# Arguments and products of a tile computed in the next tile's period, the map added in place, and row sums on TensorE

## Chip, cores and metric

The kernel runs on one core of a Trainium2 chip. The time is the device time of one execution in microseconds (us). The profile names the engines PE (TensorE), PEld (its weight loads), DVE (VectorE), ACT (ScalarE), POOL (GpSimd) and SP (SyncE, which here only issues DMAs).

## The reference

The input x is 16 images of 1024 channels of 64x64, in f32. Two layers follow one another, each as x + f(groupnorm(x)) with 32 groups.

```
layer 0: pool to 16x16, 8-head attention, upsample to 64x64, 1x1 projection, batch norm
layer 1, for each group of 32 channels (gx is the normalised x):
  x_h, x_w  = row means and column means of gx
  gated     = gx * sigmoid(w1 x_h + b1) * sigmoid(w1 x_w + b1);  x1 = groupnorm(gated)
  x2        = 1x1 conv of a depthwise 3x3 conv of gx
  wts       = softmax(mean x1) . x2 + softmax(mean x2) . x1
  freq      = mean over frequencies of |rfft2(gx)|, resized to 64x64, times a channel weight + bias
  out       = gx * sigmoid(wts + freq)
```

## The kernel before

The first 2100 us compute layer 0 up to its 16x16 maps, and store them as three bf16 parts. The rest is one loop over 128 tiles of 128 channels (4 groups, 4096 pixels), and only that part is changed. Every engine has an instruction list of its own in which a function `period(i, u)` works on tile i and on the front of tile i + 1; the functions inside it are the order of the work, written out by hand, and semaphores named after steps ("add3", "gated") tie the engines together. The Fori loops run two periods a turn.

A tile's stages before the change, with the engine and the line:

- **Front.** PE upsamples the 16x16 map a quarter at a time into PSUM (`up`, L1356 to L1358), between the four row transforms of the tile before. DVE adds each quarter to x, which SP has loaded into XS (L405), and writes the sum in another row order into X[u] (`add_low`, L976). DVE sums the rows of all 4096 pixels (L981), POOL the columns (two halves L495, five folding steps L501), ACT the squares (L588). PE sums over the group (`stats`, L1366), DVE and POOL make mean and 1/std (L991 to L1008, L504), and DVE normalises X[u] in place in one instruction (L1010).
- **Gate.** DVE joins row and column sums (L1017), PE multiplies by w1 (L1370), ACT takes one tanh for both (L593), DVE multiplies by the column gate (L1063) and by the row gate with a sum (L1068); ACT sums the squares of the result (L599).
- **Turn.** PE transposes X[u] in six fills (L1382); ACT copies each out of PSUM (L616, L618, and the pads L624, L625).
- **Spectrum.** PE's four row transforms (L1408) into PSUM pairs 1 and 2, copied out by ACT (L630); `nyquist`, and four column transforms (L1438) whose squares ACT writes (L652) and DVE adds (L1112); square roots on ACT (L636), sums on DVE (L1120).
- **Weights.** DVE's small steps from the gate's sums to one weight per channel (L1083 to L1097) with POOL's power (L491); PE's 15 shifted products (`weight_map`, L1454), a constant (L1396), the group sum (L1447), and the frequency map (L1461, L1467).
- **Back.** Both maps go through DRAM to change their layout (SP: L410 out, L419 back in four parts). PE forms the arguments a quarter at a time (`arguments`, L1489), ACT takes tanh (`back`, L681), DVE multiplies by X[u] (`multiply`, L1144); in the next period ACT halves the product and adds the mean (`add_mean`, L687), and SP stores it (L426).

The back stage ends each period: PE issues `arguments` after the last fill of the next tile, and the next `row_transform` 0 and 1 wait for the third and fourth tanh (L1404).

## Time and profile before

| | before |
|---|---|
| median of 3 runs (lowest, highest) | 9064.26 us (9059.12, 9073.19) |
| the profiled execution | 9067.82 us |
| its span, first to last instruction | 9066.0 us |
| busy, share of the span: PE / DVE / ACT / POOL | 78% / 70% / 59% / 17% |
| mean granted TensorE clock | 0.808 of full |

Starts are us from the span's beginning. An instruction that waits for data shows the wait as idle time before it, with what ended it. An instruction that has been started and is held up inside its engine shows a longer duration instead. Matmuls overlap, so the start of the next instruction says more than a row's length. A row "x16" merges 16 instructions.

### The profile page before, as it was taken

What the parts mean: (1) busy time and instruction counts of PE and PEld (TensorE: products, weight loads), DVE (VectorE), ACT (ScalarE), POOL (GpSimd) and SP (SyncE); (2) the same over time, 40 slices, a digit from 0 to 9 for tenths busy, and PEclk for the clock granted to TensorE, in tenths of its full rate; (3) what the DMA queues carried; (4) which work ended last, traced back from release to release, by engine and by line L of the source; (5) the groups of instructions that cost most, each with busy time, mean ns of one, the idle gap of its engine ahead of it and who ended that gap; (6) DMA issues with size and microseconds to landing.
All of it is one profiled execution on the core that took longest, in us unless ns stands there. A gap on an engine that the chain in (4) does not pass through costs nothing.

```text
span 9066.0 us, 133747 instructions
## 1 busy us (share of the span) xinstructions
PE 7070.6 (78%) x43910; PEld 5587.3 (62%) x43910; DVE 6304.8 (70%) x8715; ACT 5310.6 (59%) x6631; POOL 1558.1 (17%) x1194
## 2 busy tenths in 40 slices
PE   4777777776888788887888878888788888888887
PEld 3555555534666666666666666666666666666665
DVE  6666666567777777777777777777777777777776
ACT  4333333303666666666666666666666666666666
POOL 0000000012222222222222222222222222222221
PEclk7666666678888888888888888888888888888888
DMA  6333333234222222222222222222222222222222
GB/s 251 148 148 148 148 147 144 79 78 110 94 97 86 88 86 89 102 86 88 86 89 102 86 88 86 88 99 91 88 86 86 97 94 87 88 86 92 98 88 74
DMA packets 557431, 928.79 MB, mean 102 GB/s; under 512 B 423408, under 2 KB 457168, under 8 KB 524624
## 3 DMA queue, kind: packets, MB, share of 16 engines
q1 hardware_dynamic: 557280, 928.24, 28.7%
q8 instruction: 22, 0.36, 0.0%
q0 software_dynamic: 112, 0.05, 0.0%
q14 instruction: 17, 0.14, 0.0%
HBM read 614.67 MB, written 313.52 MB: 102 GB/s over the span
## 4 chain that ended last, share of the span: by engine, by line
issue 39%; PE 26%; POOL 16%; DVE 10%; ACT 3%; DMA 3%; SPq 2%; DVEq 0%; POOLq 0%; ACTq 0%
POOL arena L501 8%; POOL arena L495 7%; PE pair L1382 4%; PE pair L1408 4%; DVE arena L763 3%; PE pair L1489 3%; PE pair L1224 3%; DMA arena<-map_turn 2%; PE pair L1266 2%; PE pair L1270 2%; PE pair L1256 2%; PE pair L1245 1%; SPq L419 1%; PE pair L1229 1%; DVE arena L806 1%
## 5 line engine op out<-in xcount | busy, mean ns | idle before, releaser
L1382 PE MATMUL pair<-turn,arena 128*128 128x164 f32 x8192 | 1385.9, 324 | 297.9 <-ACT arena L618 297.9
L1382 PEld LDWEIGHTS pair<-turn,arena 128*128 128x128 f32 x8192 | 1262.9, 205 | 329.4 <-ACT arena L618 329.4
L1408 PEld LDWEIGHTS pair<-dft_row,arena 128*128 128x128 f32 x8192 | 1213.6, 235 | 204.4 <-ACT arena L681 186.9
L1408 PE MATMUL pair<-dft_row,arena 128*128 128x128 f32 x8192 | 1298.4, 324 | 2.6 <-ACT arena L625 1.5
L1489 PE MATMUL pair<-arena,argw 32*128 32x512 f32 x2048 | 743.3, 1108 | 632.4 <-DMA arena<-map_turn 524.9
L1144 DVE SCALAR_TENSOR_TENSOR arena<-arena 128x1024 f32<-128x1024 f32 x512 | 623.5, 1279 | 712.3 <-ACT arena L681 712.3
L976 DVE TENSOR_TENSOR arena<-arena,pair 128x1024 f32<-128x1024 f32 x512 | 624.2, 1219 | 520.8 <-PE pair L1358 509.6
L1438 PE MATMUL pair<-arena,dft_col 64*128 64x256 f32 (+1 forms) x8192 | 936.7, 378 | 0.0
L491 POOL TENSOR_TENSOR arena<-arena 128x1 f32<-128x1 f32 x127 | 69.6, 548 | 4726.2 <-DVE arena L1086 4726.2
L1489 PEld LDWEIGHTS pair<-arena,argw 32*128 32x128 f32 x2048 | 225.4, 304 | 980.7 <-DMA arena<-map_turn 556.6
L588 ACT ACTIVATE arena<-arena 128x4096 bf16<-128x4096 f32 x128 | 463.2, 3619 | 601.7 <-DVE arena L976 601.7
L1438 PEld LDWEIGHTS pair<-arena,dft_col 64*128 64x128 f32 x8192 | 771.4, 187 | 71.8
L501 POOL TENSOR_TENSOR arena<-arena 128x1024 f32<-128x1024 f32 (+4 forms) x640 | 749.8, 1172 | 50.2
L630 ACT ACTIVATE arena<-pair 128x1024 f32<-128x1024 f32 x512 | 522.9, 1022 | 401.2 <-PE pair L1408 400.0
L495 POOL TENSOR_TENSOR arena<-arena 128x1024 f32<-128x1024 f32 x256 | 604.2, 2360 | 524.6 <-DVE arena L976 524.6
L616 ACT ACTIVATE arena<-pair 128x216 f32<-128x216 f32 (+1 forms) x768 | 254.1, 331 | 587.1 <-PE pair L1382 587.1
L618 ACT ACTIVATE arena<-pair 128x768 f32<-128x768 f32 (+1 forms) x768 | 587.6, 768 | 0.0
L687 ACT ACTIVATE arena<-arena 128x1024 f32<-128x1024 f32 x512 | 585.0, 1143 | 0.0
L652 ACT ACTIVATE arena<-pair 128x1024 f32<-128x1024 f32 x512 | 522.2, 1020 | 101.7 <-PE pair L1438 86.9
L1063 DVE TENSOR_TENSOR arena<-arena 128x4096 f32<-128x4096 f32 x128 | 566.5, 4426 | 15.4
L981 DVE TENSOR_REDUCE arena<-arena 128x64 f32<-128x4096 f32 x128 | 565.7, 4420 | 4.4
L681 ACT ACTIVATE arena<-pair,half 128x1024 f32<-128x1024 f32 x512 | 542.7, 1113 | 42.9 <-PE pair L1489 41.3
(215 smaller groups left out, 12474.5 us busy)
## 6 DMA issues: line engine op xcount, KB each, us to landing
arena<-in_x SPq DMA_DIRECT2D x256, 2048.0 KB, 7.7
out<-arena SPq DMA_DIRECT2D x512, 512.0 KB, 2.6
arena<-low SPq DMA_DIRECT2D x768, 68.0 KB, 2.1
low<-arena SPq DMA_DIRECT2D x96, 256.0 KB, 2.8
map_turn<-arena SPq DMA_DIRECT2D x256, 64.0 KB, 1.6
arena<-map_turn SPq DMA_DIRECT2D x1024, 16.0 KB
arena<-in_w_qkv_t SPq DMA_DIRECT2D x1, 3072.0 KB, 12.3
low<-arena SPq DMA_DIRECT2D x96, 32.0 KB, 2.7
```

The costliest lines, as they stand in the source:

```text
L495: pool.tensor_tensor(TR[:, 1024 * s:1024 * s + 1024].rearrange("p (h w) -> p h w", w=64), rows[:, 0, :, s], rows[:, 1, :, s], op=ALU.add). ...
L501: pool.tensor_tensor(dst, TR[:, 0:n], TR[:, n:2 * n], op=ALU.add).then_inc(pool_front.done(f"col{k}"), 1)
L618: act.activation(XT[:, :, c0:c0 + n, :].rearrange("p q (a h) e -> p a h q e", h=m), src[:, :, :, 0:P].rearrange("p a h (q e) -> p a h q e" ...
L687: act.activation(SIG[r], SIG[r], ACT.Identity, bias=MEAN[u], scale=0.5).then_inc(scalar_back.done(f"mean{q}"), 1)
L976: dve.tensor_tensor(natural_rows(X[u], q), XS[:, s].rearrange("p (h w) -> p h w", w=64), pair[0][:, :].rearrange("p (h w) -> p h w", w=64) ...
L981: dve.tensor_reduce(RC[:, 0:64], X[u].rearrange("p (h w) -> p h w", h=64), axis=AX.X, op=ALU.add).then_inc(vector_front.done("rows"), 1)
L1063: dve.tensor_tensor(ggrid, grid, SHW[u][:, 64:128].unsqueeze(1).to_broadcast([P, 64, 64]), op=ALU.mult).then_inc(vector_gate.done("t1"), 1)
L1144: dve.scalar_tensor_tensor(SIG[r].rearrange("p (h w) -> p h w", w=64), SIG[r].rearrange("p (h w) -> p h w", w=64), PAR[u][:, 9:10], natura ...
L1382: ins = mm(at_, X[u][:, (c0 + c) * P:(c0 + c + 1) * P], turn[:, :], start=True, stop=True)
L1408: ins = mm(bank[2 + 2 * (k % 2) + c // 4][:, (c % 4) * P:(c % 4 + 1) * P], data, dft_row[:, :], start=True, stop=True)
L1438: ins = mm(dst[:, :, low_:32], dft_col[s, w], AH[s, 8 * k:8 * k + 8, t, 0:32 - low_], start=(low_ == 0), stop=(low_ == 1))
L1489: ins = mm(bank[2 * ARG_PAIRS[q] + e][:, :], argw[s, :], ROWS[s, q // 2, :], start=True, stop=True)
```

## The change

- **Arguments and products.** Tile i's `arguments`, tanh and `multiply` move from the end of period i into period i + 1, behind its row transforms. `add_mean` moves from ACT to DVE's end of that period, and SP's stores behind the map transfers.
- **Front.** DVE adds the map in place in XS, by an instruction that also sums the quarter (an accumulator). POOL sums columns from XS. ACT squares each quarter as it is added. `stats` accumulates four matmuls. Normalising reads XS and writes X[u], in four quarters. So XS is free for the next load only after the last quarter.
- **Gate.** The column gate comes first, from POOL's sums; its product is four quarters, put between the four adds of the next period. The row sums are taken from the row transform's zero frequencies by eight matmuls with a selection matrix (`rsel`), so DVE's reduction of 4096 pixels goes. Row gate, its product and the squares follow in that period.
- **Order and PSUM.** Fills and column transforms turn through three PSUM pairs rather than two. Column transform 0 waits for ACT's copy of the nyquist products, 1 and 2 for tanh 2 and 3 of the tile before, 3 for ACT's square 0. On DVE, `weights`, `constant` and `weight_map` move behind the squares; PE's `constant` waits for the last step of `weights`, PE's `column_gate` for `column_sums`. ACT's `gate_stats`, a Square over all 4096 pixels, waits for the row gate's product, and now stands ahead of the four spectrum squares. The frequency map's copy moves from DVE to ACT.

The core of the diff, in the order SP, POOL, ACT, DVE, PE:

```diff
             def load_x(i):
                 if begun(i - 1):
-                    sp.wait_ge(vector_front.sem, vector_front.at(i - 1, "add3"))
+                    sp.wait_ge(vector_front.sem, vector_front.at(i - 1, "gx2"))
+                    sp.wait_ge(pool_front.sem, pool_front.at(i - 1, "half1"))
...
                 map_out(i, 0)
+                map_in(i, 0)
+                map_out(i, 1)
+                map_in(i, 1)
                 if begun(i - 1):
                     for q in range(4):
                         store_quarter(i - 1, q)
-                map_in(i, 0)
-                map_out(i, 1)
-                map_in(i, 1)
...
             def columns(i):
...
+                    pool.tensor_tensor(TR[:, 1024 * s:1024 * s + 1024], XS[:, 2048 * s:2048 * s + 1024],
+                                       XS[:, 2048 * s + 1024:2048 * s + 2048], op=ALU.add).then_inc(pool_front.done(f"half{s}"), 1)
...
+            def period(i, u, new=True):
+                if new:
+                    columns(i + 1)
+                    front_root(i + 1, 1 - u)
+                gate_root(i)
...
+            def front(i, u, q):
...
+                act.activation(JUNK[:, 1024 * q:1024 * q + 1024], XS[:, 1024 * q:1024 * q + 1024],
+                               ACT.Square, accum_out=PAR[u][:, 17 + 2 * q:18 + 2 * q]).then_inc(scalar_front.done(f"sq{q}"), 1)
...
             def period(i, u, new=True):
-                gate_stats(i)
-                gate_softmax(i)
+                back = begun(i - 1)
                 for k in range(4):
                     rows_done(i, k)
+                    if k == 0:
+                        gate_softmax(i)
+                    if new:
+                        front(i + 1, 1 - u, k)
+                if back:
+                    sigmoid(i - 1, 0)
+                    sigmoid(i - 1, 1)
+                gate_rows(i, u)
+                if back:
+                    sigmoid(i - 1, 2)
+                    sigmoid(i - 1, 3)
+                nyquist(i)
+                gate_stats(i, new)
+                for k in range(4):
+                    squares(i, k)
                 if new:
-                    front(i + 1, 1 - u)
-                spectrum(i, u, new)
+                    gate_columns(i + 1, 1 - u)
+                root(i, 0)
+                root(i, 1)
                 group_sums(i)
                 if new:
-                    turned(i + 1, i)
+                    turned(i + 1, 1 - u, i)
                 else:
                     frequencies(i)
-                back(i)
...
+            def add_low(i, u, q):
...
+                dve.scalar_tensor_tensor(XS[:, s], XS[:, s], 1.0, pair[0][:, :], op0=ALU.mult, op1=ALU.add,
+                                         accum_out=PAR[u][:, 16 + 2 * q:17 + 2 * q]).then_inc(vector_front.done(f"add{q}"), 1)
...
-                dve.tensor_scalar(X[u], X[u], par[:, 6:7], par[:, 7:8], ALU.mult, ALU.add).then_inc(vector_front.done("gx"), 1)
+                for q in (0, 3, 1, 2):
+                    dve.tensor_scalar(natural_rows(X[u], q), XS[:, q * 1024:q * 1024 + 1024].rearrange("p (h w) -> p h w", w=64),
+                                      par[:, 6:7], par[:, 7:8], ALU.mult, ALU.add).then_inc(vector_front.done(f"gx{q}"), 1)
...
+            def gate_columns(i, u, q):
+                if q == 0:
+                    dve.wait_ge(scalar_gate.sem, scalar_gate.at(i, "sigc"))
...
-                dve.tensor_tensor(ggrid, grid, SHW[u][:, 64:128].unsqueeze(1).to_broadcast([P, 64, 64]),
-                                  op=ALU.mult).then_inc(vector_gate.done("t1"), 1)
+                s = slice(16 * q, 16 * q + 16)
+                dve.tensor_tensor(ggrid[:, s], grid[:, s], SHW[u][:, 64:128].unsqueeze(1).to_broadcast([P, 16, 64]),
+                                  op=ALU.mult).then_inc(vector_gate.done(f"t1{q}"), 1)
...
+            def row_sums(i):
+                dve.wait_ge(tensor_gate.sem, tensor_gate.at(i, "rows"))
+                dve.tensor_copy(RS, bank[7][:, 256:320]).then_inc(vector_gate.done("rows"), 1)
...
+            def period(i, u, new=True):
+                back = begun(i - 1)
+                largest(i)
                 for q in range(4):
+                    if new:
+                        add_low(i + 1, 1 - u, q)
+                    gate_columns(i, u, q)
+                row_sums(i)
+                if back:
+                    multiply(i - 1, 1 - u, 0)
+                    multiply(i - 1, 1 - u, 1)
+                gate_rows(i, u)
                 if new:
-                    add_low(i + 1, 1 - u, range(2))
-                weights(i)
-                if new:
-                    add_low(i + 1, 1 - u, range(2, 4))
-                    sums(i + 1, 1 - u)
-                constant(i)
-                weight_map(i)
+                    variance(i + 1, 1 - u)
+                gate_small(i)
+                if back:
+                    multiply(i - 1, 1 - u, 2)
+                    multiply(i - 1, 1 - u, 3)
                 nyquist(i)
                 squares(i, 0)
                 squares(i, 1)
                 if new:
-                    variance(i + 1, 1 - u)
                     normalise(i + 1, 1 - u)
-                    gate_input(i + 1, 1 - u)
                 squares(i, 2)
                 squares(i, 3)
+                weights(i)
+                constant(i)
+                weight_map(i)
                 if new:
-                    filter_mean(i + 1, 1 - u)
+                    column_sums(i + 1, 1 - u)
                 frequency_sum(i, 0)
                 frequency_sum(i, 1)
                 if new:
-                    gate_columns(i + 1, 1 - u)
-                frequency_map(i)
+                    filter_mean(i + 1, 1 - u)
+                if back:
+                    for q in range(4):
+                        add_mean(i - 1, 1 - u, q)
                 if new:
                     logits(i + 1)
-                    gate_rows(i + 1, 1 - u)
-                    gate_small(i + 1)
-                multiply(i, u)
...
+            def row_sums(i):
...
+                for t in (E_COS, O_COS):
+                    for g in range(NG):
+                        ins = mm(bank[7][32 * g:32 * g + 32, 256:320], AH[:, :, t, 0], rsel[:, (2 * g + t) * 64:(2 * g + t + 1) * 64],
+                                 start=(t == E_COS), stop=(t == O_COS))
+                ins.then_inc(tensor_gate.done("rows"), 1)
...
             def period(i, u, n, new=True):
...
                 for k in range(4):
                     row_transform(i, k)
                     if new:
                         up(i + 1, 1 - u, k)
+                if back:
+                    arguments(i - 1, 0)
+                row_sums(i)
+                if back:
+                    arguments(i - 1, 1)
+                row_gate(i)
+                if back:
+                    arguments(i - 1, 2)
+                    arguments(i - 1, 3)
+                if new:
+                    stats(i + 1, 1 - u)
+                nyquist(i)
                 weight_map(i)
+                for k in range(4):
+                    column_transform(i, k)
                 constant(i)
-                nyquist(i)
-                for k in range(4):
-                    column_transform(i, k, new)
-                    if new and k == 1:
-                        stats(i + 1, 1 - u)
+                if new:
+                    column_gate(i + 1)
                 group_sum(i)
                 if new:
-                    gate(i + 1, 1 - u)
-                    for k in range(3):
-                        turn_fill(i + 1, 1 - u, k)
-                    pointwise(i + 1)
+                    turn_fill(i + 1, 1 - u, 0)
+                    turn_fill(i + 1, 1 - u, 1)
                 frequency_turn(i)
                 if new:
+                    turn_fill(i + 1, 1 - u, 2)
                     turn_fill(i + 1, 1 - u, 3)
                 frequency_map(i)
                 if new:
+                    pointwise(i + 1)
                     turn_fill(i + 1, 1 - u, 4)
+                    turn_fill(i + 1, 1 - u, 5)
                     logits(i + 1)
-                    turn_fill(i + 1, 1 - u, 5)
-                arguments(i, new)
```

## Rows read from the trace of the kernel before

**Rows 1.** The page, busy time of the engines.

```profile
PE 7070.6 (78%) x43910; PEld 5587.3 (62%) x43910; DVE 6304.8 (70%) x8715; ACT 5310.6 (59%) x6631; POOL 1558.1 (17%) x1194
```

**Rows 2.** One line's instructions over the whole span: ns min/median/max, first and last start (L1017).

```profile
L1017 DVE TENSOR_SCALAR arena<-arena x128: 337/341/345, 2135.1 to 8987.8; 128x128 f32<-128x128 f32 x128
```

**Rows 3.** Timeline, PE, one period: start us, us, line, count, idle before.

```profile
5019.85 2.00 PE L1408 MATMUL pair<-dft_row,arena 128*128 128x128 f32 x16
...
5036.08 1.92 PE L1447 MATMUL pair<-arena 128*32 128x512 f32 x16
5038.94 0.49 PE L1370 MATMUL pair<-arena,w1bd 128*128 128x128 f32 x2 [0.94 <-DVE arena L1017]
5039.27 3.50 PE L1382 MATMUL pair<-turn,arena 128*128 128x164 f32 x24
...
5051.51 1.89 PE L1382 MATMUL pair<-turn,arena 128*128 128x164 f32 x12
...
5058.20 3.79 PE L1489 MATMUL pair<-arena,argw 32*128 32x512 f32 x12 [4.02 <-DMA arena<-map_turn]
...
5064.86 3.78 PE L1408 MATMUL pair<-dft_row,arena 128*128 128x128 f32 x16
```

**Rows 4.** Windows: stretch, length, busy time of engines, PEclk, DMA share, GB/s.

```profile
5054.20:5058.20 4.00, 0.00 (x0) 0.00 (x1) 3.01 (x6) 1.10 (x5) 0.00 (x0) 0.82 0.13 30
...
5064.90:5068.60 3.70, 3.70 (x20) 3.64 (x19) 2.81 (x3) 3.63 (x2) 0.00 (x0) 0.50 0.00 0
```

**Rows 5.** Timeline, one DVE instruction beside POOL, and the same one in the last tile.

```profile
5019.65 2.35 POOL L495 TENSOR_TENSOR arena<-arena 128x1024 f32<-128x1024 f32 x1
5019.79 2.23 DVE L1089 TENSOR_TENSOR arena<-arena 128x1 f32<-128x1 f32 x1 [0.66 <-POOL arena L491]
...
9018.56 0.16 DVE L1089 TENSOR_TENSOR arena<-arena 128x1 f32<-128x1 f32 x1 [0.35 <-POOL arena L512]
```

**Rows 6.** DVE lines over the whole span: ns min/median/max.

```profile
L976 DVE TENSOR_TENSOR arena<-arena,pair x512: 1212/1220/1223, 2115.5 to 8974.0; 128x1024 f32<-128x1024 f32 x171
L981 DVE TENSOR_REDUCE arena<-arena x128: 4419/4420/4421, 2123.8 to 8975.3; 128x64 f32<-128x4096 f32 x128
L1010 DVE TENSOR_SCALAR arena<-arena x128: 2411/2412/2417, 2132.7 to 8985.5; 128x4096 f32<-128x4096 f32 x128
L1063 DVE TENSOR_TENSOR arena<-arena x128: 4425/4426/4427, 2137.3 to 8994.1; 128x4096 f32<-128x4096 f32 x128
L1068 DVE SCALAR_TENSOR_TENSOR arena<-arena x128: 4417/4418/4422, 2142.0 to 9001.5; 128x4096 f32<-128x4096 f32 x128
L1112 DVE TENSOR_TENSOR arena<-arena x512: 677/684/948, 2175.5 to 9035.6; 128x512 f32<-128x512 f32 x171
```

**Rows 7.** Groups by shape, POOL, 5000 to 5400 us: busy us, mean ns, idle.

```profile
L501 POOL TENSOR_TENSOR arena<-arena 128x1024 f32<-128x1024 f32 x7 | 16.6, 2365 | 0.5
L501 POOL TENSOR_TENSOR arena<-arena 128x512 f32<-128x512 f32 x7 | 8.9, 1273 | 0.5
L501 POOL TENSOR_TENSOR arena<-arena 128x256 f32<-128x256 f32 x7 | 7.9, 1126 | 0.6
```

**Rows 8.** Timeline, DVE's four products, and ACT's last pad, square sums, one spectrum square.

```profile
5062.83 4.87 DVE L1144 SCALAR_TENSOR_TENSOR arena<-arena 128x1024 f32<-128x1024 f32 x4 [5.55 <-ACT arena L681]
...
5055.15 0.19 ACT L625 ACTIVATE arena<-pair 64x36 f32<-64x36 f32 x1
5065.99 3.60 ACT L599 ACTIVATE arena<-arena 128x4096 bf16<-128x4096 f32 x1
5085.21 1.03 ACT L652 ACTIVATE arena<-pair 128x1024 f32<-128x1024 f32 x1 [0.67 <-PE pair L1438]
```

**Rows 9.** Timeline, last tile: the weights' first and last step on DVE.

```profile
9017.67 0.16 DVE L1083 SCALAR_TENSOR_TENSOR arena<-arena 128x1 f32<-128x1 f32 x1 [2.09 <-ACT arena L599]
...
9019.34 0.22 DVE L1097 SCALAR_TENSOR_TENSOR arena<-colw,arena 128x1 f32<-128x1 f32 x1
```

**Rows 10.** The page, DMA issues: count, KB each, median us to landing.

```profile
arena<-in_x SPq DMA_DIRECT2D x256, 2048.0 KB, 7.7
```

More of the change, by code:

```diff
@@ L249, in build @@
         SIG = [carve(1024) for _ in range(4)]
-        TR = carve(2048)
         JUNK = carve(PIX, BF16)
         ROWS = carve(1024).rearrange("r (p x) -> r p x", p=2)
-        RC = carve(P)
-        CATS = [carve(P) for _ in range(2)]
+        TR = carve(2048)
+        RC = carve(64)
+        RS = carve(64)
+        CS = carve(64)
+        MEAN = carve(1)
         FRL = carve(GC)
@@ L259, in build @@
         PAR = [carve(32) for _ in range(2)]
-        MEAN = [carve(1) for _ in range(2)]
         SM = carve(64)
@@ L306, in build @@
         vector_front = steps("vector_front", [f"add{q}" for q in range(4)]
-                   + ["rows", "total", "mean", "msq", "var", "shift", "std", "offset", "r64", "gx", "cat"])
-        scalar_front = steps("scalar_front", ["sq"])
+                             + ["mean", "msq", "var", "shift", "std", "r64", "offset"] + [f"gx{q}" for q in (0, 3, 1, 2)])
+        scalar_front = steps("scalar_front", [f"sq{q}" for q in range(4)])
         pool_front = steps("pool_front", ["half0", "half1"] + [f"col{k}" for k in range(5)] + ["rstd"])
@@ L622, in turned @@
                         frequencies(before)
+                    if k == 3:
+                        if before is not None:
+                            frequency_map(before)
+                        else:
+                            gate_columns(i, u)
                 edge = bank[2][:, TURN + P:2 * TURN].rearrange("p (t g) -> p t g", g=NG)
@@ L636, in root, with nyquist @@
                 act.activation(part_, part_, ACT.Sqrt).then_inc(scalar_spectrum.done(f"root{s}"), 1)
[L638 removed]
+            def nyquist(i):
                 act.wait_ge(tensor_spectrum.sem, tensor_spectrum.at(i, "nyq"))
@@ L670, in frequencies @@
                     act.wait_ge(tensor_back.sem, tensor_back.at(i - 1, "fmap"))
-                act.activation(TS, bank[4][:, 0:128], ACT.Copy).then_inc(scalar_spectrum.done("fm"), 1)
-            def back(i):
-                for q in range(4):
-                    act.wait_ge(tensor_back.sem, tensor_back.at(i, f"arg{q}"))
-                    r = ARG_ROWS[q]
-                    if begun(i - 1):
-                        act.wait_ge(stored[r], 16 * (i))
-                    rows = SIG[r].rearrange("p (h w) -> p h w", w=W)
-                    act.activation(rows if r < 2 else rows[:, ::-1, :], pair[ARG_PAIRS[q]][:, :].rearrange("p (h w) -> p h w", w=W),
-                                   ACT.Tanh, bias=half[:, 1:2], scale=0.5).then_inc(scalar_back.done(f"sig{q}"), 1)
@@ new lines, in sigmoid @@
+            def sigmoid(i, q):
+                act.wait_ge(tensor_back.sem, tensor_back.at(i, f"arg{q}"))
+                r = ARG_ROWS[q]
+                if begun(i - 1):
+                    act.wait_ge(stored[r], 16 * (i))
+                rows = SIG[r].rearrange("p (h w) -> p h w", w=W)
+                act.activation(rows if r < 2 else rows[:, ::-1, :], pair[1 + q % 2][:, :].rearrange("p (h w) -> p h w", w=W),
+                               ACT.Tanh, bias=half[:, 1:2], scale=0.5).then_inc(scalar_back.done(f"sig{q}"), 1)
@@ L1148, in period, with multiply @@
[L1148 to L1157 removed]
+            def multiply(i, u, q):
+                if q == 0:
+                    if begun(i - 1):
+                        dve.wait_ge(vector_out.sem, vector_out.at(i - 1, "mean3"))
+                    dve.tensor_copy(MEAN, PAR[u][:, 2:3]).then_inc(vector_back.done("mean"), 1)
+                dve.wait_ge(scalar_back.sem, scalar_back.at(i, f"sig{q}"))
+                r = ARG_ROWS[q]
+                dve.scalar_tensor_tensor(SIG[r].rearrange("p (h w) -> p h w", w=64),
+                                         SIG[r].rearrange("p (h w) -> p h w", w=64), PAR[u][:, 9:10], natural_rows(X[u], r),
+                                         op0=ALU.add, op1=ALU.mult).then_inc(vector_back.done(f"mul{q}"), 1)
@@ L1196, in _ @@
             period(NT - 1, 1, new=False)
+            for q in range(4):
+                multiply(NT - 1, 1, q)
+            for q in range(4):
+                add_mean(NT - 1, 1, q)
         @block.tensor
@@ L1526, in _ @@
             stats(0, 0)
-            gate(0, 0)
+            column_gate(0)
+            for k in range(4):
+                turn_fill(0, 0, k)
             pointwise(0)
+            turn_fill(0, 0, 4)
+            turn_fill(0, 0, 5)
             logits(0)
-            for k in range(len(TURN_FILLS)):
-                turn_fill(0, 0, k)
             period(0, 0, 0)
@@ L1538, in _ @@
             period(NT - 1, 1, 0, new=False)
+            for q in range(4):
+                arguments(NT - 1, q, last=True)
 def laid_out(inputs):
```

358 lines of the change are left out of this document (171 added, 187 removed).

## Prediction

> **What bounds the kernel now.** I read the page first: no engine is full, PE has 78% and DVE 70% of the span [rows 1], so a tile's period is a chain of waits, not a throughput. One line that runs once a tile gives its length: 128 starts from 2135.1 to 8987.8 are (8987.8 - 2135.1) / 127 = 53.96 us a tile [rows 2]. PE's timeline shows where PE stands still: 4.02 us before `arguments`, for the map that comes back from DRAM. That wait and the arguments themselves (5058.20 to 5064.86) are 10.7 us at the end of each period [rows 3]. That is what the change hides. The stretch behind it is slow too: with PE idle the granted clock fell, and the row transform ran at 0.50 [rows 4], 1.2 of 2.4 GHz, 3.78 us instead of 2.00 [rows 3].
>
> The second thing to see is POOL. One DVE step on a single element per partition lasts 2.23 us while a POOL addition is under way, and 0.16 in the last tile, where POOL has none [rows 5]. It ended at 5022.02, so it was let go at 5021.86, and POOL's addition shut DVE out for some 2.1 us. The other way round, POOL's fold of 256 lasts 1.13 where its wider folds (2.37, 1.27) lead one to expect 0.7 [rows 7]: DVE's two-input adds are begun ahead of it there. DVE's reduction, which reads one SBUF tensor, lay under the same POOL steps in every tile and shows 4419 to 4421 ns [rows 6]: one SBUF input doesn't wait. Most of POOL's column steps lie beside it. The change removes it, and what DVE does there instead has two SBUF inputs: quarter gates, products and the row gate.
>
> **The new period, from row transform 0 to the next.** All durations are of the one profiled execution, 9067.82 us, 3.6 above the median of the runs.
>
> *To the row gate.* A row transform is 2.0 [rows 3], so the first map quarter is in PSUM at about 2.4. An add that reads PSUM is 1.22 [rows 6]; with a sum beside it, not in the trace, I take 1.3 (between 1.22 and 1.36). A quarter of the column gate's product is 4.43 / 4 and a start-up, 1.2 [rows 6]. Four of each and a small step: 10.3, so DVE would be through at 12.7. POOL's first half sum is released by the second add; the quarter product that DVE has already begun holds it off, then it holds off the third product by 0.8: 13.5. The second half sum waits for the fourth product and takes the port to 15.6. Only then come two products, 1.2 each since four take 4.87 [rows 8], and a step of 0.2: 18.2. The row gate waits for that step, and in that gap POOL's first fold (1024 wide, as long as a half sum: 2.37 [rows 7]) goes in: 20.3. The row gate is 4.42 [rows 6]: 24.8. Unknown is who wins between two products. Either they run as a pair, as here, since they overlap in rows 8 (4.87 is less than four times 1.28), or POOL's first fold goes between them and the next (1.27 [rows 7]) ahead of the row gate: 26.1. I take the pair, and keep the other.
>
> *To the column gate.* ACT's squares of 4096 stand ahead of the spectrum squares and wait for the row gate: 3.7. Then a spectrum square 1.0 [rows 8], two DVE adds of them 1.6 [rows 6], normalising in quarters 0.5 + 4 x 0.7 (a quarter of 2.41 and a start-up [rows 6]), two more adds 1.3, the weights 1.9 (9017.67 to 9019.56 [rows 9]), then a PE product, two DVE steps and the column sums, 1.3 by an estimate from the steps of 0.2 in rows 9 and PE's gate product of 0.5 [rows 3]. Sum 14.1: PE's column gate is at 38.9. PE's fourth column transform ends some 7 us before that; `constant` waits for the weights, and group sum and fills are queued behind it.
>
> *To the next row transform.* In PE's order: gate 0.3, group sum 1.9, four fills of 1.75 (24 matmuls of 3.50 are two), three small products 1.4 (an estimate), 10.6; from the fifth fill to ACT's last pad 3.8 (5051.51 to 5055.34) [rows 3, 8]. 14.4 at the full clock. PE was nearly idle for 6 us, longer than the 4.0 after which rows 4 show 0.50. That costs between nothing and 3.6 (group sum and one fill at half rate); I take 2.0, near the 1.8 that the row transform lost.
>
> **Sum:** 24.8 + 14.1 + 16.4 = 55.3 us, against 53.96: +1.34 x 127 = +170. The first part takes 10 more than before, the tail gives back 9. The two ends differ by about -3: the first tile has no row gate ahead of its fills (-7, from the 4.4 and part of the other 4.4 in rows 6), the last tile's back is not overlapped and has four half-adds more (+4). 9064.3 + 170 - 3 = 9231; I say 9230.
>
> **Costed at nothing.** The eight row-sum matmuls (at most the group sum's 1.9 [rows 3], as many instructions with wider operands) and three more stats lie on PE while DVE waits for POOL. ACT loses four adds of the mean; they go to DVE's end of the period, where DVE waits for PE's fills. ACT's quarter squares and the table load that moves to the softmax lie under DVE's adds; uncovered, they would delay the third and fourth row transform. On SP, x's load now waits for the last normalised quarter, about 34, and takes 7.7 [rows 10]; it is wanted at 2.4 of the next period, some 15 later. Behind that wait stands the weight map's transfer, whose data come at 38.6. The stores go behind the map reloads and are wanted by a tanh 13 into the next period. The map's way through DRAM, for which PE idled 4.02, now has four row transforms to land. POOL's power for the weights is queued behind the folds, which end by 28; it is wanted at 35.
>
> **A rule weighed.** The rows show the lock for a TENSOR_TENSOR, not for SCALAR_TENSOR_TENSOR, of which products and row gate are made; in the trace before they never meet POOL. The Trainium skill, page "SBUF — State Buffer", section "Who interferes with whom", says that any VectorE instruction with two SBUF inputs excludes a GpSimd instruction that reads SBUF, that whichever starts first keeps the port to its end, and that the other fully blocks. By that rule the sum is the one above; by the TENSOR_TENSOR row alone it is the first rival.
>
> **Rivals.**
> 1. *Faster: the lock does not reach the products.* They then start with the first tanh, about 14.7, and the row gate ends at 21.8: period 52.3, 127 x -1.66 - 3 = -214, 8850. With PE's clock kept as well, 50.3 and 8600. For it: no product met POOL before. Against it: two SBUF inputs, as the step that waited. It decides if products last 1.28 beside POOL. Chance 0.28.
> 2. *Slightly faster or level: the lock holds, the clock does not fall* at the column gate: 53.3, 8975. The clock did stay up in part of a 4 us gap, 0.82 [rows 4]; the gap here is longer. Chance 0.14, of which 0.04 within 0.2% (18 us), about what a measurement of this kernel can tell from no change, and 0.01 slower.
> 3. *Slower still: the normalising quarters run at one element per cycle.* They write every second row, two of them backwards, where the old one wrote 4096 in a row at 2.41; at the rate of 4.43 for 4096, four cost 2.4 more, on the path: 57.7, 9535. For it: the new access pattern. Against it: a short inner run of 64 is all that changes. Chance 0.10.
>
> That the change would not do what it says I leave out: the arguments do leave the end of the period, and the reduction does go.
>
> **Numbers.** Forecast 0.48, its own range 9110 (clock loss near nothing in part of the periods) to 9400 (fold between the products, 56.6). Slower by over 0.2%: 0.48 + 0.10 + 0.01 = 0.59; within: 0.04; faster: 0.28 + 0.09 = 0.37. The 8-in-10 range goes from 8800, which leaves out the part of rival 1 with the clock kept (0.11), to 9540, which leaves out the worst of rival 3.
>
> **What would show it.** Right: products or the third quarter gate lasting 2 us or more, POOL's second half sum and first fold next to them; the row gate ending near 25; PE idle about 6 us ahead of `constant` and a granted clock near 0.5 in group sum and fills; starts of a once-a-tile line 55 apart. Wrong: products at 1.28 throughout, a row gate that ends by 22, normalising quarters of 1.28, or a row transform that waits for the map or for a store.

## The result and the profile after

The changed kernel takes 9416.8 us (median of 4 runs, 9400.3 to 9434.6) against 9068.7 for the kernel before in the same session: a ratio of 1.038, 95% interval 1.0352 to 1.0409. It is slower, and by twice what the forecast of 9230 said.

The page's busy line, beside [rows 1]: DVE has 250 us more, and POOL 1020 more, though its work is what it was: the column sums and two powers a tile.

```profile
PE 7491.5 (80%) x46982; PEld 5851.7 (62%) x46982; DVE 6556.1 (70%) x10635; ACT 4926.0 (52%) x7143; POOL 2580.2 (27%) x1194
```

Over the whole span, the line that answers to [rows 2], and the group sum's matmul (ns min/median/max, first and last start):

```profile
L1095 DVE TENSOR_SCALAR arena<-arena x128: 185/190/193, 2176.0 to 9359.9; 128x64 f32<-128x64 f32 x128
L1516 PE MATMUL pair<-arena x2048: 593/1061/1062, 2209.5 to 9392.8; 128*32 128x512 f32 x187
```

A tile takes (9359.9 - 2176.0) / 127 = 56.57 us, against 53.96. 127 times the difference is 331 of the 355 us by which the two profiled executions differ (9421.4 and 9066.0 of span). Most of the rest has nothing to do with the change: a memset at the end of the first layer, which is the same in both kernels, starts at 2124.1 here instead of 2104.1 in the kernel before, and at 2102.8 again in one of the runs below (no_fold).

Now one period, in the three parts of the prediction. The timeline of DVE and POOL up to the end of the row gate (start us, duration us, engine, line, ..., idle before); the row transform of this period starts at 5002.27:

```profile
5010.84 2.25 DVE L1101 TENSOR_TENSOR arena<-arena 128x1024 f32<-128x1024 f32 x1
...
5014.72 3.26 POOL L502 TENSOR_TENSOR arena<-arena 128x1024 f32<-128x1024 f32 x1 [2.71 <-DVE arena L1012]
5016.85 2.21 DVE L1185 SCALAR_TENSOR_TENSOR arena<-arena 128x1024 f32<-128x1024 f32 x1 [0.89 <-ACT arena L712]
5018.06 3.22 POOL L508 TENSOR_TENSOR arena<-arena 128x1024 f32<-128x1024 f32 x1
5018.99 3.38 DVE L1185 SCALAR_TENSOR_TENSOR arena<-arena 128x1024 f32<-128x1024 f32 x1
5022.29 1.26 DVE L1115 TENSOR_SCALAR arena<-arena 128x64 f32<-128x64 f32 x1
5023.57 0.73 POOL L508 TENSOR_TENSOR arena<-arena 128x256 f32<-128x256 f32 x1
5023.58 5.00 DVE L1117 SCALAR_TENSOR_TENSOR arena<-arena 128x4096 f32<-128x4096 f32 x1
```

Read ends, not starts. POOL's half sum ends at 5017.98; the first product, begun at 5016.85, ends 1.08 later. POOL's fold, begun at 5018.06, ends at 5021.28, 2.2 after that product; the second product, begun at 5018.99, ends 1.09 after the fold. Of two such instructions the one that began first is worked to its end while the other engine's waits, so each row holds a wait and then its own work. From the first product to the step of the row gate (L1115) this comes out as turns, one instruction each, since each engine's next instruction begins, and waits, while the other's is worked. At the row gate it need not. The gate and POOL's fold of 256 columns begin within 0.01 us of each other in 126 tiles. In 53 of them the fold goes first, as above. In 73 the gate goes first, right behind the step, as in the period that begins at 4889.59:

```profile
4910.78 4.43 DVE L1117 SCALAR_TENSOR_TENSOR arena<-arena 128x4096 f32<-128x4096 f32 x1
4910.78 5.02 POOL L508 TENSOR_TENSOR arena<-arena 128x256 f32<-128x256 f32 x1
```

So the row gate ends 25.6 us behind the row transform in those 73 periods and 26.2 in the 53. The same DVE lines in the last tile, where POOL has no sums left:

```profile
9371.54 1.28 DVE L1185 SCALAR_TENSOR_TENSOR arena<-arena 128x1024 f32<-128x1024 f32 x1 [0.31 <-ACT arena L712]
9374.34 0.19 DVE L1115 TENSOR_SCALAR arena<-arena 128x64 f32<-128x64 f32 x1
9374.56 4.43 DVE L1117 SCALAR_TENSOR_TENSOR arena<-arena 128x4096 f32<-128x4096 f32 x1
```

PE's timeline of the same period, and windows over it (stretch, length, busy time of PE, PEld, DVE, ACT, POOL, then PEclk, DMA share, GB/s): the three parts of the prediction first, then the stretch of the group sum.

```profile
5002.27 2.05 PE L1480 MATMUL pair<-dft_row,arena 128*128 128x128 f32 x16 [1.28 <-ACT arena L655]
...
5022.68 5.92 PE L1523 MATMUL pair<-shifts,arena 128*128 128x128 f32 x30
5041.30 0.58 PE L1470 MATMUL pair<-arena,group_cols 128*128 128x1 f32 x2 [5.70 <-DVE arena L1143]
5042.87 0.69 PE L1444 MATMUL pair<-arena,w1bd 128*128 128x64 f32 x2 [0.98 <-DVE arena L1083]
5043.49 3.64 PE L1516 MATMUL pair<-arena 128*32 128x512 f32 x16
...
5059.45 2.05 PE L1480 MATMUL pair<-dft_row,arena 128*128 128x128 f32 x16 [1.28 <-ACT arena L655]
```

```profile
5002.27:5028.51 26.24, 24.37 (x168) 19.69 (x168) 22.64 (x21) 14.58 (x22) 16.76 (x6) 0.80 0.29 98
5028.51:5042.87 14.36, 7.67 (x67) 6.60 (x66) 11.03 (x33) 7.47 (x6) 1.76 (x4) 0.82 0.23 78
5042.87:5059.45 16.58, 15.30 (x96) 12.10 (x96) 7.54 (x20) 11.07 (x21) 0.00 (x0) 0.84 0.19 72
...
5041.30:5047.10 5.80, 4.81 (x21) 1.64 (x21) 1.42 (x4) 3.47 (x4) 0.00 (x0) 0.50 0.69 291
```

26.2, 14.4 and 16.6 us, where 24.8, 14.1 and 16.4 were forecast; over all tiles but the first and last the means are 25.9, 14.4 and 16.4. PE stands idle for 5.70 us ahead of `constant`, and the group sum then runs at a granted clock of 0.50, 1.2 of 2.4 GHz: 3.64 us instead of 1.92 [rows 3]. The wait for the map through DRAM is gone, as the change means it to be.

### The profile page after: what moved, and what is told of

Its sections match the earlier page's. It is cut to its first block, busy times and chain, and to the rows that moved or that the text cites. A ratio compares the mean times of both kernels' runs of the same rounds, so it can differ in the third digit from the quotient of the medians.

```text
span 9421.4 us, 143212 instructions
## 1 busy us (share of the span) xinstructions
PE 7491.5 (80%) x46982; PEld 5851.7 (62%) x46982; DVE 6556.1 (70%) x10635; ACT 4926.0 (52%) x7143; POOL 2580.2 (27%) x1194
## 4 chain that ended last, share of the span: by engine, by line
PE 36%; DVE 30%; issue 25%; ACT 6%; POOL 1%; DVEq 1%; ACTq 0%; SPq 0%; DMA 0%; POOLq 0%
PE pair L1439 12%; DVE arena L1185 6%; DVE arena L1012 5%; PE pair L1516 5%; DVE arena L803 3%; PE pair L1281 3%; PE pair L1480 3%; DVE arena L1101 3%; DVE arena L1039 2%; ACT arena L683 2%; DVE arena L1158 2%; PE pair L1323 2%; PE pair L1327 2%; DVE arena L1115 2%; PE pair L1313 1%
## 5 line engine op out<-in xcount | busy, mean ns | idle before, releaser
L508 POOL TENSOR_TENSOR arena<-arena 128x1024 f32<-128x1024 f32 (+4 forms) x640 | 1469.7, 2296 | 50.2
L1185 DVE SCALAR_TENSOR_TENSOR arena<-arena 128x1024 f32<-128x1024 f32 x512 | 1030.2, 2051 | 124.8 <-ACT arena L712 124.8
L1012 DVE SCALAR_TENSOR_TENSOR arena<-arena,pair 128x1024 f32<-128x1024 f32 x512 | 668.5, 1306 | 470.6 <-PE pair L1410 459.4
L1101 DVE TENSOR_TENSOR arena<-arena 128x1024 f32<-128x1024 f32 x512 | 756.6, 1478 | 17.0
L606 ACT ACTIVATE arena<-arena 128x1024 bf16<-128x1024 f32 x512 | 538.0, 1051 | 388.2 <-DVE arena L1012 388.2
L1523 PE MATMUL pair<-shifts,arena 128*128 128x128 f32 x3840 | 702.1, 366 | 0.0
L1523 PEld LDWEIGHTS pair<-shifts,arena 128*128 128x128 f32 x3840 | 677.7, 278 | 8.2
L660 ACT ACTIVATE arena<-pair 128x1024 f32<-128x1024 f32 x512 | 519.9, 1016 | 275.5 <-PE pair L1480 275.5
L1166 DVE TENSOR_REDUCE arena<-arena 128x32 f32<-128x1056 f32 x256 | 308.8, 1248 | 459.3 <-ACT arena L666 459.3
L1117 DVE SCALAR_TENSOR_TENSOR arena<-arena 128x4096 f32<-128x4096 f32 x128 | 599.1, 4680 | 4.4
```

The source lines that it names most:

```text
L508: pool.tensor_tensor(dst, TR[:, 0:n], TR[:, n:2 * n], op=ALU.add).then_inc(pool_front.done(f"col{k}"), 1)
L1012: dve.scalar_tensor_tensor(XS[:, s], XS[:, s], 1.0, pair[0][:, :], op0=ALU.mult, op1=ALU.add, accum_out=PAR[u][:, 16 + 2 * q:17 + 2 * q]). ...
L1101: dve.tensor_tensor(ggrid[:, s], grid[:, s], SHW[u][:, 64:128].unsqueeze(1).to_broadcast([P, 16, 64]), op=ALU.mult).then_inc(vector_gate.d ...
L1117: dve.scalar_tensor_tensor(ggrid, ggrid, 1.0, SHW[u][:, 0:64].unsqueeze(2).to_broadcast([P, 64, 64]), op0=ALU.mult, op1=ALU.mult, accum_ou ...
L1185: dve.scalar_tensor_tensor(SIG[r].rearrange("p (h w) -> p h w", w=64), SIG[r].rearrange("p (h w) -> p h w", w=64), PAR[u][:, 9:10], natura ...
L1523: ins = mm(bank[6][:, 0:128], TP[:, tap, 1 + d:33 + d, :].rearrange("p h g -> p (h g)"), shifts[:, n * P:(n + 1) * P], start=(n == 0), sto ...
```

## The experiments

All are edits of the changed kernel, each timed beside runs of the kernel before on the same chip. The period is worked out as above, from the first and the last start of the line that makes the column gate from its tanh (L1095 above).

| run | time, us (runs) | ratio to before (95%) | period, us |
|---|---|---|---|
| changed kernel | 9416.8 (4) | 1.0380 (1.0352 to 1.0409) | 56.57 |
| no_fold | 9087.9 (10) | 1.0008 (0.9998 to 1.0019) | 54.09 |
| double_fold | 9604.5 (1) | 1.058, no interval | 57.96 |
| clock_hold | 9185.3 (4) | 1.0120 (1.0102 to 1.0138) | 54.68 |
| fold_late | 8735.5 (4) | 0.9623 (0.9604 to 0.9643) | 51.28 |
| late_wmap | 8545.3 (4) | 0.9422 (0.9403 to 0.9441) | 49.78 |
| early_fills | 8408.5 (4) | 0.9268 (0.9249 to 0.9288) | 48.65 |
| all_moves | 8504.3 (4) | 0.9376 (0.9357 to 0.9395) | 49.45 |
| no_gpsimd | 8282.0 (4) | 0.9113 (0.9093 to 0.9134) | 47.72 |
| vector_tree | 7891.5 (4) | 0.8702 (0.8680 to 0.8724) | 44.75 |

**What POOL's sums cost (no_fold).**

```diff
-pool.tensor_tensor(TR[:, 1024*s:1024*s+1024], XS[:, 2048*s:2048*s+1024], XS[:, 2048*s+1024:2048*s+2048], ...)
+pool.tensor_tensor(TR[:, 1024*s:1024*s+64], XS[:, 2048*s:2048*s+64], XS[:, 2048*s+1024:2048*s+1088], ...)
...
+# the five folds: 64 columns each
```

> Leaves out most of the column sums: each of GpSimd's seven adds takes 64 columns only, so the column gate is computed from a part of its sums; everything else stands. Theory LOCK (an add of GpSimd and a VectorE instruction with two SBUF inputs do not run together, and the five that GpSimd got in between lie on the path): the stretched instructions give back their excess over the undisturbed ones (third column quarter 1.03, fourth add 0.39, products 0 and 1 3.04, the row gate's step 1.07, the row gate 0.57: 6.1 us), less some tenths for the sigmoids that the products then wait for. The row gate ends 20.5 to 21.2 us after the row transform begins instead of 26.2, the other two stretches stay at 14.4 and 16.6, the period is 51 us and the time 8640 to 8730 us. Rival QUEUE (the order of the sigmoids, the row gate's tanh and the gate's weights is what sets the stretch, and only shows up as long instructions): what VectorE gains it waits for ScalarE or TensorE, under 1 us a period: 9290 us or more.

Measured: 9087.9 us. The lock is real: products and row gate are back at their own length. The gain is not: 2.5 us a period, where the lock theory expected 5.6. One period (its row transform starts at 5117.67) shows why; DVE's, PE's and ACT's timelines, then the window of the weight map:

```profile
5131.22 2.61 DVE L1185 SCALAR_TENSOR_TENSOR arena<-arena 128x1024 f32<-128x1024 f32 x2 [0.91 <-ACT arena L712]
5134.09 4.43 DVE L1117 SCALAR_TENSOR_TENSOR arena<-arena 128x4096 f32<-128x4096 f32 x1
...
5136.80 6.45 PE L1523 MATMUL pair<-shifts,arena 128*128 128x128 f32 x30
5143.18 7.07 PE L1506 MATMUL pair<-arena,dft_col 64*128 64x256 f32 x64
...
5156.55 0.69 PE L1444 MATMUL pair<-arena,w1bd 128*128 128x64 f32 x2 [0.99 <-DVE arena L1083]
...
5145.20 1.02 ACT L683 ACTIVATE arena<-pair 128x1024 f32<-128x1024 f32 x1 [2.85 <-PE pair L1506]
```

```profile
5135.10:5142.30 7.20, 7.20 (x38) 7.12 (x39) 6.75 (x10) 4.06 (x4) 0.55 (x1) 0.50 0.00 0
```

The row gate ends at 5138.5, 20.8 after the row transform. But the column gate comes at 5156.55, 18.0 after it instead of 14.4. ACT, which had waited for DVE, now waits 2.85 us for PE, whose weight map stands ahead of the column transforms and runs at a clock of 0.50. This period is one of some 55 of 126 with 18.0; in the others it is 16.2 to 17. Over all tiles the row gate ends 5.1 us earlier (20.8 for 25.9) and the column gate comes 2.8 later behind it (17.2 for 14.4). So behind the lock lay PE's queue, and both theories had a part of it. The whole of what the change loses against the kernel before is what POOL's sums cost, for without them the ratio is 1.0008.

**Twice the suspected cost (double_fold).**

```diff
+pool.wait_ge(pool_front.sem, pool_front.at(i, "half1"))
+pool.tensor_tensor(TR[:, 0:1024], XS[:, 0:1024], XS[:, 1024:2048], op=ALU.add)
```

> One more add of 1024 columns on GpSimd in each tile, between the second half and the folds; the results are the same as after. LOCK: one more turn of about 2.35 to 3.3 us is taken between VectorE's products and the row gate, so the period grows by 2.3 to 3.3 us and the time to 9700 to 9840 us, with one more VectorE instruction before the row gate's end stretched by over 2 us. QUEUE: GpSimd's sums are wanted only 12 us later, so nothing moves: within 40 us of 9417.

Measured: 9604.5 us, 1.4 a period: neither 0 nor 2.3. DVE's timeline behind the first product:

```profile
5032.86 3.37 DVE L1188 SCALAR_TENSOR_TENSOR arena<-arena 128x1024 f32<-128x1024 f32 x1
5036.15 2.35 DVE L1118 TENSOR_SCALAR arena<-arena 128x64 f32<-128x64 f32 x1
5038.54 5.54 DVE L1120 SCALAR_TENSOR_TENSOR arena<-arena 128x4096 f32<-128x4096 f32 x1
```

The second product is as long as before, 3.37, beside the additional add. This pushes the folds back by one place: the step of the row gate meets the one of 1024 (2.35) where it met that of 512 (1.26). The row gate meets that of 512, and in 126 tiles it is 5.54 long, where it was 5.00 in 53 and 4.43 in 73. Over all tiles the row gate ends 2.0 us later (27.8 for 25.9); 0.6 of it is given back behind the column gate (15.85 for 16.41), for a reason that no run shows, and 1.4 stays. So what DVE pays goes by its own instructions, and not by the sum of POOL's work: each one that finds a POOL addition begun waits for that one addition, and a long DVE instruction waits no more often than a short one.

**The clock (clock_hold).**

```diff
+for _ in range(20):
+    mm(bank[6][:, 386:512], ident[:, :], ident[:, 0:126], start=True, stop=True)
 constant(i)
```

> Twenty matmuls of the identity with 126 of its columns, into columns of a bank that nothing reads, fill TensorE's queue between the last column transform and the constant, where it had 5.7 us without work; the results are the same. Theory CLOCK (it is TensorE's idle stretch behind the wait for the weights that lets the granted clock fall to 0.50): the group sum takes 1.9 to 2.0 us instead of 3.64, the column gate 0.4 instead of 0.7, and the first fills some tenths less; the stretch from the column gate to the next row transform is 14.2 to 14.6 instead of 16.6, the period 54.1 to 54.6, the time 9100 to 9170 us. Rival (the clock falls whatever stands in the queue, or the fills wait for ScalarE's copies anyway): the stretch keeps 16 us or more, 9340 us or more.

Measured: 9185.3 us, 15 above the range, and 1.9 a period less. PE's timeline has the twenty matmuls and, behind them, the group sum at its old length (so in 100 of 128 tiles; in 25 it is still above 3 us):

```profile
5026.80 4.73 PE L1577 MATMUL pair<-ident 128*128 128x126 f32 x40
5034.14 1.92 PE L1516 MATMUL pair<-arena 128*32 128x512 f32 x16
```

Matmuls that nobody reads save 230 us: the fallen clock costs some 2.5% of this kernel, 1.9 us a period where the prediction took 2.0.

**The sums put where DVE waits (fold_late).**

```diff
 def columns(i):
     if begun(i - 1):
+        pool.wait_ge(vector_gate.sem, vector_gate.at(i - 1, "kc"))
...
-    columns(i + 1); front_root(i + 1); gate_root(i)
+    front_root(i + 1); gate_root(i); columns(i + 1)
...
+# column sums, column gate and its tanh at the end of the period; x's load behind the first map's store
```

> The same work, put elsewhere: GpSimd's seven adds wait for the weights' last step of the tile before, so that they run beside the fills; the column sums, the column gate and its tanh follow at the end of the period; the load of x is issued behind the store of the first map. LOCK: the stretch to the row gate's end falls to 20.5 to 21.2 us as without the folds, the column gate leaves the chain (its 0.7 us and the wait of about 1 us in front of it), and the filter's small two-input instructions are stretched instead, 12 of them in a stretch where VectorE has 6 us to spare: period 49 to 50.5, time 8450 to 8640 us. QUEUE: the filter's mean, stretched by up to 2.3 us for each of its five two-input steps, makes the pointwise matmul and with it fill 4 and the next row transform late: period 55 or more, 9200 us or more.

Measured: 8735.5 us, 95 above the range; PE's queue, which no_fold showed, is a candidate for that, and the next run tests it. The same work as in the changed kernel takes 7% less time. It also beats no_fold, which has less work, by 2.8 us a period. Some 1.7 of that is the column gate, which no longer stands in front of the group sum: PE gets from `constant` to the group sum in 0.52 us, where it took 2.19 in the period of no_fold above. The lock is still there, on the filter's small steps; POOL's two half sums and DVE's timeline:

```profile
5005.81 4.67 POOL L506 TENSOR_TENSOR arena<-arena 128x1024 f32<-128x1024 f32 x2 [1.26 <-DVE arena L1145]
5006.89 2.40 DVE L1168 TENSOR_REDUCE arena<-arena 128x32 f32<-128x1056 f32 x2
...
5010.61 2.34 DVE L1063 TENSOR_TENSOR arena<-arena 128x9 f32<-128x9 f32 x1
5012.98 1.32 DVE L1066 TENSOR_SCALAR arena<-arena 128x9 f32<-128x9 f32 x1
```

Nine columns in 2.34 us, where the same step takes 0.16 in the changed kernel, without POOL beside it; the step below it, 1.32, takes 0.23 there. The two reductions, 1.2 each, run beside POOL's half sums and are not touched.

**What lay behind the lock (late_wmap).**

```diff
 arguments(i - 1, 0)
+weight_map(i, 0, 6)
 row_sums(i); arguments(i - 1, 1); row_gate(i)
+weight_map(i, 6, 15)
...
-nyquist(i); weight_map(i)
+nyquist(i)
```

> As with the folds behind the weights, and the 15 matmuls of the weight map moved ahead: 6 behind the arguments 0, 9 behind the row gate's matmul, so that they no longer stand between the Nyquist matmuls and the column transforms. Theory TENSOR (with GpSimd's adds gone from the row stretch it is TensorE's queue that came last, 4.9 us of weight map and the column transforms behind it, so that ScalarE's squares wait for TensorE): squares 2 and 3 come 1.5 to 3 us earlier, the period falls from 51.2 to 48.2 to 49.7, time 8350 to 8550 us. Rival (ScalarE's squares of the gated map and VectorE's normalise are as late as TensorE): 8690 to 8760 us, no change against the folds behind the weights.

Measured: 8545.3 us, 1.5 a period less than fold_late: PE's queue was next, as no_fold's timeline said. PE's timeline:

```profile
5016.40 0.59 PE L1471 MATMUL pair<-arena,group_cols 128*128 128x1 f32 x2 [5.96 <-DVE arena L1146]
5016.91 3.64 PE L1517 MATMUL pair<-arena 128*32 128x512 f32 x16
```

The weight map now takes 3.83 us in its two pieces, at a clock of 1.00, where fold_late took 4.94 at 0.71, and the column transforms no longer stand behind it. Part of the gain is given back, since PE idles 5.96 us for the weights, and the group sum is at 3.64 again where fold_late had it at 3.23.

**PE's order (early_fills).** POOL's sums stay where the change put them.

```diff
 column_transform(i, 0 to 3)
-constant(i); column_gate(i + 1); group_sum(i)
-turn_fill(i + 1, 0); turn_fill(i + 1, 1)
+turn_fill(i + 1, 0); column_gate(i + 1); turn_fill(i + 1, 1)
+constant(i); group_sum(i); turn_fill(i + 1, 3)
 ...
+# DVE: column sums behind normalise; ACT: fill 0's copies ahead of the tanh and the roots
```

> The same work as after, in another order, GpSimd's adds where the change put them: TensorE's fills 0 and 1 and the column gate stand ahead of the constant and the group sum, fill 3 ahead of fill 2; VectorE's column sums behind normalise, the filter's mean ahead of the frequency sums; ScalarE's copies of fill 0 ahead of the column gate's tanh and the roots. Theory ORDER (behind the row gate it is the queues' order that sets the end: TensorE has two fills to do in the 5.7 us in which it waits for the weights): the stretch to the row gate's end keeps 26 us; from there to the next row transform 23.5 to 25 us instead of 31, with the group sum at 1.9 to 2.2 us since TensorE no longer runs dry; period 49.5 to 51.5, time 8400 to 8690 us. Rival COPIES (the fills wait for ScalarE's copies and the bank of the group sum anyway, and only the clock is gained, as with the twenty matmuls): 9100 to 9200 us.

Measured: 8408.5 us, in the range; stretch and period are a little better than expected. From the row gate's end (5016.36) to the next row transform it is 22.8 us instead of 30.9. PE's timeline and the window of that stretch:

```profile
5024.70 1.93 PE L1443 MATMUL pair<-turn,arena 128*128 128x164 f32 x12 [1.58 <-DVE arena L1043]
5029.62 1.92 PE L1520 MATMUL pair<-arena 128*32 128x512 f32 x16
...
5039.13 2.05 PE L1484 MATMUL pair<-dft_row,arena 128*128 128x128 f32 x16 [0.18 <-ACT arena L659]
```

```profile
5016.40:5039.10 22.70, 20.09 (x158) 16.87 (x156) 18.28 (x51) 18.17 (x26) 1.66 (x4) 1.00 0.28 98
```

The clock stays at 1.00 throughout. By clock_hold some 1.9 of the 7.9 us a period are clock. The other 6 come from the order: fills and their copies are done while PE waited for the weights, and the frequency sums no longer stand ahead of the filter's mean. No run takes these moves apart.

**Everything together (all_moves, no_gpsimd, vector_tree).** The first takes the three moves, halves normalise around the first squares, and has POOL fold down to 512 columns only.

> The three moves together (GpSimd's adds behind the weights, the weight map ahead, the fills 0 and 1 ahead of the constant), the first half of normalise ahead of the squares, and GpSimd's last three folds (256, 128, 64 columns) done as one reduction of 512 on VectorE. If the terms add up, the row gate ends at 21 us, the squares at 30, and the rest of the fills takes 13 to 15 us behind them: period 43.5 to 46, time 7650 to 7980 us. What can hold it up: TensorE's own work, 44.6 us a period with the folds behind the weights, of which some 1.5 us is the low clock, so that no period can be under 43; or the load of x, which waits for GpSimd's second half and lands some 8 us later, close to the next tile's first add: period 47 to 48.5, 8100 to 8300 us.

Measured: 8504.3 us, worse than early_fills alone. DVE's and PE's timelines:

```profile
5048.22 2.28 DVE L1072 TENSOR_TENSOR arena<-arena 128x1 f32<-128x1 f32 x1
5050.62 2.32 DVE L1077 TENSOR_SCALAR arena<-arena 128x9 f32<-128x9 f32 x1
5057.20 0.80 PE L1547 MATMUL pair<-natural,arena 128*128 128x128 f32 x2 [5.82 <-DVE arena L1182]
```

Neither thing that the expectation named: I had put the filter's mean ahead of the frequency sums, and there its small steps, stretched beside POOL, hold up the frequency sums and with them PE, 5.82 us. early_fills has that order too, but there POOL's folds lie elsewhere. So the next run takes the folds off POOL.

```diff
-# POOL: columns(i + 1)
+dve.tensor_reduce(RC, X[u].rearrange("p (r w) -> p w r", w=64), axis=AX.X, op=ALU.add)
```

> The same results with no folds on GpSimd at all: VectorE sums the normalised map's columns in one reduction (4.4 us) behind the frequency sums, where the run with all moves left it waiting; the weight map ahead, the first half of normalise ahead of the squares, fills 0 and 1 ahead of the constant, the frequency sums behind the filter's mean, two of the four additions of the mean put at the head of the next period. If what kept the run with all moves at 48.9 us was the filter's mean, stretched beside GpSimd's adds from 2.1 to 8 us and TensorE's frequency turn 5.8 us behind it: the filter takes 2.1 us again, TensorE does not wait for the frequency sums, the period is 43 to 45 us (TensorE's own work is about 43) and the time 7600 to 7850 us. Rival (the load of x or VectorE's reduction in front of the column gate is next): 46 to 48 us, 7980 to 8250 us.

Measured: 8282.0 us, above both ranges. What it was to test came out: the filter's mean takes 2.5 us instead of 8.4, and PE no longer waits for the frequency sums. But DVE's reduction takes 7.08 us, and PE waits for the logits behind it.

```profile
5019.90 7.08 DVE L1074 TENSOR_REDUCE arena<-arena 128x64 f32<-128x4096 f32 x1
...
5027.60 0.64 PE L1455 MATMUL pair<-arena,group_ones 128*128 128x32 f32 x2 [3.79 <-DVE arena L1086]
```

```diff
-dve.tensor_reduce(RC, ...)
+for n in (2048, 1024, 512, 256, 128, 64):
+    dve.tensor_tensor(RC if n == 64 else TR[:, 0:n], src[:, 0:n], src[:, n:2 * n], op=ALU.add)
```

> As the run without GpSimd's folds, with the same column sums as six VectorE adds of 2048, 1024, 512, 256, 128 and 64 columns with their inputs in order, instead of the one reduction that reads every 64th element and took 7.08 us (the row sums' reduction of the kernel before, with elements in order, took 4.42); the logits between the second and the third add. If the reduction's stride is what was long, and what TensorE waited for at the head of the row transform: the adds take 5 to 5.5 us (2.4, 1.2, 0.7 and three small ones, by the gate's product of 1024 columns at 1.22), TensorE waits 0.5 to 2 us instead of 3.8, the period falls from 47.8 to 45 to 46.3, the time 7920 to 8100 us. If the adds take as long as the reduction, or the load of x is next: 8200 us or more.

Measured: 7891.5 us, a ratio of 0.870 to the kernel before, better than expected. Groups by shape, DVE (busy us, mean ns):

```profile
L1078 DVE TENSOR_TENSOR arena<-arena 128x2048 f32<-128x2048 f32 x128 | 292.1, 2282 | 0.0
L1078 DVE TENSOR_TENSOR arena<-arena 128x1024 f32<-128x1024 f32 x128 | 156.8, 1225 | 4.4
```

With the smaller four (684, 425, 292 and 226 ns) that is 5.1 us against 7.08. With [rows 6], where a reduction of this shape with its elements in order took 4.42, this speaks for the stride as what made it long. In a window of one period (44.80 us) PE has matmuls under way for 42.15, at a mean clock of 0.96, so little of this period is left in which PE stands still.

## Why the prediction was right and wrong

**Right: the sign, the mechanism, the second and third part.** The two-input instructions of the row stretch meet POOL and pay (rival 1, that the lock does not reach them, falls on the first product). The column gate came 14.4 us behind the row gate, 14.1 forecast; the next row transform 16.4 behind that in the mean, as forecast, with the idle stretch of 6 us (5.70) and the clock at 0.50. Rival 2, the clock that stays, falls with the group sum at 3.64. Rival 3 falls on a row of the changed kernel, four normalising quarters at 0.74 each, not 1.28:

```profile
5035.26 2.97 DVE L1039 TENSOR_SCALAR arena<-arena 128x1024 f32<-128x1024 f32 x4
```

**Wrong: the term "to the row gate", at the fork "who wins between two products".** I took products 0 and 1 as a pair, with POOL's first fold behind them, 24.8, and kept the fold between them, 26.1. The term measured 25.9, and the fold lies between the products in 126 tiles: it began while product 0 was still being worked, and product 1 finds it begun (5018.06 and 5018.99). The argument for the pair was that products overlap in [rows 8]; there POOL has no addition under way. The step of the row gate, which I priced at 0.2, waits too (1.26), and in 53 tiles so does the row gate (5.00 for 4.43). The kept end gives a period of 56.6 and a time of 9400; measured were 56.57 and 9416.8. That it comes so close is partly luck: it has dearer products and folds than were measured (1.2 for 1.08, 1.27 for the 1.07 that the step waits) and no wait of the row gate itself. Of the forecast's miss of 187 us the period, 1.27 longer than 55.3, makes 161. Over all tiles this term is 1.1 over, the second part 0.3 and the third nothing. For the rest there are the 20 us by which the first layer ended later in the profiled execution, which have no cause that the traces show.

**A term put at nothing that was not nothing.** Of what was costed at nothing, nothing ends a wait in the rows above. But the eight row-sum matmuls were to lie on PE without a price, and the instruction beside them is longer than its like:

```profile
5013.02 1.61 DVE L1012 SCALAR_TENSOR_TENSOR arena<-arena,pair 128x1024 f32<-128x1024 f32 x1
...
5013.23 0.70 PE L1460 MATMUL pair<-row_sel,arena 128*32 128x64 f32 x16 [0.43 <-ACT arena L660]
```

The fourth add takes 1.6 where the three others take 1.22, and POOL's second half sum waits for it. The traces of all nine experiments show the same, with or without POOL's sums: a 1024-wide add or quarter gate of DVE that lies beside these matmuls takes about 1.6, and one that does not takes 1.2 where it does not meet POOL either. The sum hid it, since its four adds were taken at 1.3 each. No run leaves these matmuls out, so that they are the cause is not shown.

**Wrong too: the price of rival 1.** Its 52.3 us without the lock took the second part as fixed at 14.1. no_fold shows 54.1: with an earlier row gate the column transforms behind PE's weight map, at half clock, are what ACT's squares wait for, and the second part is 17.2. In the prediction PE's fourth column transform "ends some 7 us before that"; of this slack 5.1 were asked for, and the transform that ACT waits for first is the first one, not the fourth. If no_fold stands for it, the rival would have been level with the kernel before, not 2% faster.

## What to carry to other kernels

When work with two SBUF inputs is moved to VectorE, look for every GpSimd instruction that it will then lie beside, and count the wait for one GpSimd instruction for each VectorE instruction that can find one begun, short ones included; or put GpSimd's work beside reductions and waits. Price a lock by what is late next on the other queues, not by its own length: here TensorE took back half of what its removal gained. And where TensorE waits for a chain of small steps, give it work that is ready, since it loses the wait and then the clock; in this kernel that order was worth nearly three times the change's loss.

## What the runs showed of the hardware that I had not expected

A DVE and a POOL instruction that exclude each other go in the order in which they began, also when several are queued on either side. That looks like strict turns, and is not: where the two began within 0.01 us of each other, the row gate went first in 73 tiles, right behind another DVE instruction, and the fold in 53. A TENSOR_SCALAR with one tensor input waits as well when it runs beside POOL's additions: 1.26 for 0.19 on 64 columns, 1.32 for 0.23 on 9. So "one SBUF input doesn't wait", which the prediction took from a reduction, holds for the reductions only, which keep their 1.2 (fold_late). A reduction of 4096 elements whose inner step is 64 elements takes 7.08 us; with the elements in order it took 4.42 [rows 6].
